# A per-batch scale for the expert's part, accumulating DMAs that begin behind the second x, and the additions of one group of W1 in a row

## The edit

The eight loads and squarings of all experts are gone. Instead SyncE loads the expert of the next batch into `e_stage` (`load_next_expert`), ScalarE squares it once per batch (`next_e_square`), its sum rides as a third column in the matmul `x_total`, and `x_scales` works out the expert's scale of that batch (`eh_scales`). The first expert's load stands ahead of the loads of the sums' first blocks; GpSimd starts its accumulating DMAs only when the second x has landed, and does the three of a group in a row, groups in the order 0, 1, 3, 2, where before those of groups 0 and 1 took turns. ScalarE's and VectorE's splits of the sums and of the experts in batch 1 move accordingly.

```diff
             def load_next_expert(b):
+
+                e = sp.value_load(idx[0:1, bass.ds(b, 1)], min_val=0, max_val=E - 1)
+                if first_full(b):
+                    sp.wait_ge(s_lo_done, s_order[0] + 1)
+                else:
+                    sp.wait_ge(next_e_squared, b - FULL)
+                sp.dma_start(e_stage[:, 0], we[bass.ds(e, 1)].rearrange("a p n -> (a p) n")).then_inc(next_e_loaded, 16)
+
             def full_batch(b, par, last=False):
 
+                if not last:
+                    load_next_expert(b + 1)
                 load_half(b, 0)
...
@@ SyncE, start
             load_w2(2)
+            load_expert(0, 0)
             load_s(0)
             load_s(1)
 
...
             load_w2(3)
-            load_expert(0, 0)
-            sp.dma_start(b2_sb[:, :], b2).then_inc(b2_loaded, 16)
 
             sp.wait_ge(w1_lo_done, 2)
             sp.dma_start(w1_again, w1[0]).then_inc(w1_reloaded, 16)
...
                 load_x(1, 1, k)
+            sp.dma_start(b2_sb[:, :], b2).then_inc(b2_loaded, 16)
             load_s(3)
 
             sp.wait_ge(w1_lo_done, D + 1)
             load_s(2)
             reload_w2(0)
+            load_expert(1, 1, D)
 
             sp.wait_ge(s_lo_done, s_order[3] + 1)
             sp.dma_start(x_raw[:, 0], x[0]).then_inc(first_x_again, 16)
-            load_expert(1, 1, D)
             reload_w2(1)
+            load_next_expert(FULL)
...
@@ GpSimd
-            for k in range(3):
-                add_s(0, k)
-                add_s(1, k)
-            for d in (3, 2):
+            pool.wait_ge(x_loaded[1], 64)
+            for d in S_ORDER:
                 for k in range(3):
                     add_s(d, k)
-            for e in range(E):
-                if e > 1:
-                    pool.wait_ge(all_e_squared, e - 1)
-                else:
-                    pool.wait_ge(s_lo_done, s_order[e] + 1)
-                nc.gpsimd.dma_start(e_stage[:, e % 2], we[e]).then_inc(all_e_loaded[e % 2], 16)
...
@@ ScalarE
+            def next_e_square(b):
+
+                act.wait_ge(next_e_loaded, 16 * (b - FULL) + 16)
+                act.wait_ge(x_all_done, b)
+                square(x_max[:, 2:3], e_stage[:, 0], e_stage[:, 0]).then_inc(next_e_squared, 1)
...
@@ ScalarE, full_batch
                 keep(b, 2, 2)
+                if not last:
+                    next_e_square(b + 1)
                 gelus(b, par, 2)
...
@@ ScalarE, second_batch
                 keep(b, 0, 1)
-                s_split(2)
+                s_split(1)
                 keep(b, 0, 2)
-                residual(b - 1, 1 - par)
                 gelus(b, par, 0)
-                e_square(1)
+                s_split(3)
                 last_gelus(b, par, 0)
 
                 keep(b, 1, 0)
                 h_split(b, par, 0)
+                e_square(1)
+                keep(b, 1, 1)
                 w2_s_split(0)
-                keep(b, 1, 1)
+                ht_split(b, par, 0)
+                keep(b, 1, 2)
+                residual(b - 1, 1 - par)
+                gelus(b, par, 1)
+                s_split(2)
+                last_gelus(b, par, 1)
...
@@ ScalarE, start
             w1_split(0, 0, 3)
-            s_split(0)
             for i in (P1, P2, P6):
                 x_split(1, 1, i)
             h_split(0, 0, 2)
             w2_split(2)
+            s_split(0)
             for i in (P5, P7, P4, P3):
                 x_split(1, 1, i)
-            s_split(1)
-            s_split(3)
             e_split(0, 2)
...
@@ VectorE, x_scales
-                if full(b) and not first_full(b):
+                if full(b):
+                    eh_scales(b, of[:, 2:3])
                     nc.vector.tensor_scalar(undo2[:, par], out_inv[:, :], inv[:, par, 1:2], None, ALU.mult)
...
+            def eh_scales(b, of):
+
+                base = 5 * (b - FULL)
+                nc.vector.tensor_tensor(eh_top[:, :], of, w2_top_all[:, :], ALU.max).then_inc(eh_step, 1)
+                dve.wait_ge(eh_step, base + 1)
+                power(root(eh_top[:, :], eh_step, base + 1), w_exps[:, :], out_inv[:, 1:2], eh_scale[:, :], TOP_SUMS,
+                      eh_step, base + 3)
...
@@ VectorE, second_batch
-                s_split(2)
+                s_split(1)
                 c22(b, 0)
+                s_split(3)
                 c12(b, 0)
...
                 finish(b - 1, 1 - par, 0)
-                e_split(b, 0)
-                e_split(b, 1)
-                c22(b, 1)
-                ht_split(b, 0, par)
                 finish(b - 1, 1 - par, 1)
+                s_split(2)
+                e_scales(b, par)
                 c12(b, 1)
...
@@ TensorE
             def x_total(b):
                 pe.wait_ge(x_max_done, b + 1)
+                if full(b):
+                    pe.wait_ge(next_e_squared, b - FULL + 1)
...
-                    if d == 1 and i == P2 and not full(b):
+                    if d == 1 and i == P7 and not full(b):
                         e_total(b)
-                    if d == 0 and i == P6 and first_full(b):
-                        pe.wait_ge(all_e_squared, E)
-
-                        total(all_e_tops, all_e_squares[:, :], False).then_inc(all_e_all_done, 1)
```

More of the change, by code:

```diff
@@ L125, in build @@
         w_max = sb("w_max", [P, D], BF16)
-        all_squares = sb("all_squares", [P, D + 2 + E], BF16)
-        w2_squares, e_squares, all_e_squares = all_squares[:, :D], all_squares[:, D:D + 2], all_squares[:, D + 2:]
+        all_squares = sb("all_squares", [P, D + 2], BF16)
+        w2_squares, e_squares = all_squares[:, :D], all_squares[:, D:D + 2]
         e_stage = sb("e_stage", [P, 2, HID], F32)
         first_x_max = sb("first_x_max", [P, KC], BF16)
-        x_max = sb("x_max", [P, 2], BF16)
+        x_max = sb("x_max", [P, 3], BF16)
         all_exps = sb("all_exps", [P, 4], I32)
@@ L135, in build @@
         singles = sb("singles", [P, 10], F32)
-        (gelu_warm, all_e_top, all_e_scale, h_slope, h_base, w1_top_all, first_top, w2_top_all, w2_scale, e_scale
+        (gelu_warm, eh_top, eh_scale, h_slope, h_base, w1_top_all, first_top, w2_top_all, w2_scale, e_scale
          ) = (singles[:, n:n + 1] for n in range(10))
@@ L153, in build @@
         w1_tops, w2_tops, first_x_tops = tops[:, 0:D], tops[:, D:2 * D], tops[:, 2 * D:2 * D + KC]
-        x_tops, e_tops, all_e_tops = tops[:, 12:14], tops[:, 14:15], tops[:, 16:16 + E]
+        x_tops, e_tops = tops[:, 16:19], tops[:, 14:15]
         xy = out_ps[:, 1].rearrange("p (j n) -> p j n", j=2)
-        late_x_tops = xy[:, 0, 0:2]
+        late_x_tops = xy[:, 0, 0:3]
         heads = out_ps[:, 0].rearrange("p (j n) -> p j n", j=2)
@@ L173, in build @@
         b2_loaded = sem("b2_loaded")
-        all_e_loaded = [sem("all_e_loaded_even"), sem("all_e_loaded_odd")]
+        next_e_loaded = sem("next_e_loaded")
         eh_loaded = sem("eh_loaded")
@@ L190, in build @@
         e_all_done = sem("e_all_done")
[L191 to L194, removed]
+        next_e_squared = sem("next_e_squared")
+        eh_step = sem("eh_step")
         first_step = sem("first_step")
@@ L470, in reload_w2, with load_next_expert @@
                 sp.dma_start(w2_s_sum, w2p[half]).then_inc(w2_reloaded, 16)
+            def load_next_expert(b):
+                e = sp.value_load(idx[0:1, bass.ds(b, 1)], min_val=0, max_val=E - 1)
[4 more added lines that the diff above has]
+                sp.dma_start(e_stage[:, 0], we[bass.ds(e, 1)].rearrange("a p n -> (a p) n")).then_inc(next_e_loaded, 16)
             def full_batch(b, par, last=False):
+                if not last:
+                    load_next_expert(b + 1)
                 load_half(b, 0)
@@ L620, in e_square @@
                 square(e_squares[:, b:b + 1], e_raw[:, :, :].rearrange("p d n -> p (d n)"), junk).then_inc(e_squared, 1)
-            def all_e_square(e):
-                act.wait_ge(all_e_loaded[e % 2], 16 * (e // 2) + 16)
-                square(all_e_squares[:, e:e + 1], e_stage[:, e % 2], e_stage[:, e % 2]).then_inc(all_e_squared, 1)
+            def next_e_square(b):
+                act.wait_ge(next_e_loaded, 16 * (b - FULL) + 16)
+                act.wait_ge(x_all_done, b)
+                square(x_max[:, 2:3], e_stage[:, 0], e_stage[:, 0]).then_inc(next_e_squared, 1)
             def s_split(d):
@@ L702, in eh_split @@
                 act.wait_ge(eh_loaded, 32 * half_number(b, half) + 32)
-                if first_full(b):
-                    act.wait_ge(all_e_scaled, 1)
                 group_free(act, b - 1, 2 * half + 1)
@@ L708, in eh_split @@
                                      eh_raw[:, :, 0:2].rearrange("p g k n -> p g (k n)"), ACT.Copy,
-                                     scale=all_e_scale[:, :]).then_inc(eh_hi_done, 1)
+                                     scale=eh_scale[:, :]).then_inc(eh_hi_done, 1)
             def s1_split(half):
@@ L728, in es_split @@
                                      eh_raw[:, :, 2:4].rearrange("p g k n -> p g (k n)"), ACT.Copy,
```

(58 more changed lines are left out.)

## The program it belongs to

```python
# x: (16, 512, 512); indices: (16,), each 0..7
# W1: (512, 2048), W2: (2048, 384), We: (8, 2048, 128)
h = gelu(einsum('bni,ih->bnh', x, W1) + b1)            # exact gelu
shared_x = einsum('bnh,ho->bno', h, W2) + b2           # 384 columns
expert_x = einsum('bnh,bhp->bnp', h, We[indices]) + be[indices][:, None, :]
out = x + concatenate([shared_x, expert_x], axis=-1)
```

## The kernel as it stood

| quantity | before |
| --- | --- |
| median of 3 executions | 1228.0 us (1225.23 to 1230.05) |
| profiled execution: its own time / span of the trace | 1225.61 us / 1223.8 us |
| busy PE / DVE / ACT, share of span | 98% / 86% / 66% |
| PE busy in 0 to 290 us / in 290 to 1223 us (933 us) | 271.4 us / 928.0 us |
| matmuls and granted TensorE clock, 42 to 46 us | 18, 1.00 |
| 46 to 50 us | 0, 0.99 |
| 50 to 54 us | 0, 0.50 |
| 54 to 58 us | 3, 0.50 |
| 58 to 62 us | 10, 0.50 |
| 62 to 66 us | 17, 0.80 |
| 66 to 70 us | 21, 1.00 |
| one small VectorE operation of `x_scales` (128x2 or 128x4) | 0.14 to 0.22 us |
| squaring of one expert on ScalarE, 128x2048 (x8, 122.9 to 172.8 us) | 1.90 us |
| from batch 2's first `keep` on, one batch | about 69.5 us |

### Profiler output for the unedited kernel

How to read it: one execution, slowest core, us unless ns; L and a number is a source line. 1 busy time by engine, 2 the same in 40 slices (tenths; PEclk the granted TensorE clock), 3 DMA queues, 4 the chain that set the end, 5 groups by cost and what they waited for, 6 DMA issues and landing times.

```text
span 1223.8 us, 26624 instructions
## 1 busy us (share of the span) xinstructions
PE 1199.3 (98%) x10445; PEld 1023.1 (84%) x10445; DVE 1057.0 (86%) x1437; ACT 801.7 (66%) x1066; POOL 15.1 (1%) x24
## 2 busy tenths in 40 slices
PE   9699999999999999999999999999999999999998
PEld 5245777888888888888888888888888888888887
DVE  7486778898999889889898899889898888998886
ACT  4586877676667657567676666657567566666653
POOL 0110000000000000000000000000000000000000
PEclk9899999999999999999999999999999999999999
DMA  8975531213112120210203102120221213012101
GB/s 338 268 175 187 187 120 35 70 36 104 36 36 70 69 69 35 76 62 35 69 35 103 35 35 69 69 69 35 70 68 34 69 35 103 35 34 69 70 35 36
DMA packets 41506, 97.28 MB, mean 79 GB/s; under 512 B 6112, under 2 KB 6368, under 8 KB 37984
## 3 DMA queue, kind: packets, MB, share of 16 engines
q1 hardware_dynamic: 38416, 80.51, 19.1%
q0 software_dynamic: 2880, 15.73, 5.3%
q10 hardware_dynamic: 144, 0.26, 0.1%
HBM read 79.71 MB, written 16.78 MB: 79 GB/s over the span
## 4 chain that ended last, share of the span: by engine, by line
PE 80%; DVE 11%; issue 3%; DMA 2%; ACT 2%; SPq 1%; DVEq 0%; ACTq 0%
PE banks L1657 13%; PE banks L1659 13%; PE banks L1658 13%; PE q_ps L1657 8%; PE q_ps L1659 8%; PE q_ps L1658 8%; PE out_ps L1657 6%; PE out_ps L1658 6%; PE out_ps L1659 6%; DVE h_ring L1011 2%; DMA x_raw<-x_dram 2%; DVE x_lo L1011 1%; DVE x_max L988 1%; DMA be_sb<-be_dram 1%; DVE w_lo L1011 1%
## 5 line engine op out<-in xcount | busy, mean ns | idle before, releaser
L1657 PE MATMUL banks<-x_hi,w_hi 128*128 128x256 f16 (+1 forms) x1704 | 467.1, 274 | 7.0 <-ACT kept L775 4.6
L1659 PE MATMUL banks<-x_hi,w_lo 128*128 128x256 f16 (+1 forms) x1704 | 467.0, 274 | 0.0
L1658 PE MATMUL banks<-x_lo,w_hi 128*128 128x256 f16 (+1 forms) x1704 | 467.0, 274 | 0.0
L1011 DVE SCALAR_TENSOR_TENSOR h_ring<-u,scale,h_ring 128x1536 f16<-128x1536 f32 (+2 forms) x125 | 261.0, 2090 | 27.5 <-ACT h_ring L655 21.3
L775 ACT ACTIVATE kept<-banks 128x512 f32<-128x512 f32 x180 | 106.1, 589 | 150.3 <-PE banks L1659 150.3
L1657 PEld LDWEIGHTS banks<-x_hi,w_hi 128*128 128x128 f16 x1704 | 166.7, 98 | 34.6 <-ACT kept L775 4.4
L1658 PEld LDWEIGHTS banks<-x_lo,w_hi 128*128 128x128 f16 x1704 | 166.7, 98 | 24.2 <-issue 0.3
L1659 PEld LDWEIGHTS banks<-x_hi,w_lo 128*128 128x128 f16 x1704 | 166.7, 98 | 21.9
L808 ACT ACTIVATE u<-u,b_sb,undo 128x512 f32<-128x512 f32 x120 | 91.1, 806 | 91.8 <-DVE u L1298 91.8
L655 ACT ACTIVATE h_ring<-u,scale 128x2048 f16<-128x2048 f32 x59 | 117.7, 1995 | 38.1 <-DVE u L1190 38.0
L1657 PE MATMUL q_ps<-h_ring,w_hi 128*128 128x256 f16 (+1 forms) x504 | 140.8, 279 | 0.0
(11 more groups left out here) (202 smaller groups left out, 2140.5 us busy)
## 6 DMA issues: line engine op xcount, KB each, us to landing
out_dram<-x_raw SPq DMA_DIRECT2D x62, 256.0 KB, 2.3
x_raw<-x_dram SPq DMA_DIRECT2D x60, 256.0 KB, 4.2
t_sum<-w2o_dram SPq DMA_DIRECT2D x28, 512.0 KB, 3.7
t_sum<-we_dram SPq DMA_DIRECT2D x28, 512.0 KB, 4.3
e_stage<-we_dram POOLq DMA_DIRECT2D x8, 1024.0 KB, 5.4
h_ring<-w_dram SPq DMA_DIRECT2D x3, 1024.0 KB, 8.9
h_ring<-first_dram SPq DMA_DIRECT2D x2, 1024.0 KB, 5.8
x_raw<-w_dram SPq DMA_DIRECT2D x2, 1024.0 KB, 15.8
```

Of the source, the lines that this page charges most:

```text
L1011: return nc.vector.scalar_tensor_tensor(to, of, s, hi, ALU.mult, ALU.subtract)
L1657: nc.tensor.matmul(ps, hi, v_hi, start=start, stop=False, skip_group_check=True)
L1658: nc.tensor.matmul(ps, hi, v_lo, start=False, stop=False, skip_group_check=True)
L1659: return nc.tensor.matmul(ps, lo, v_hi, start=False, stop=stop, skip_group_check=True)
```

## Measured

Run time went up by 0.67%.

The changed kernel takes 1237.35 us (median of 8 executions, 1233.97 to 1239.49), the kernel before, run beside it, 1229.36 us (8 executions, 1225.23 to 1230.59). The ratio is 1.0067, interval 1.0051 to 1.0084: slower by 8 us. The profiled execution took 1238.32 us, its span is 1236.5 us. The spans of the two profiles differ by 12.7 us, more than the medians, since the profiled execution of before lies 3.8 us under its median and that of after 1.0 us over.

What follows compares the result with a forecast made beforehand. The prediction took TensorE to be busy almost throughout, losing time at the start. Its terms, -11 - 2.6 - 1 + 4 + 2 = -8.6 us, gave about 1219 us, range 1209 to 1229.

Steps and rivals of the forecast that it cites:

- The gain at the start: At TensorE's wait for the second x's maximum: 11 of 11.9 us saved, plus about 2.6 us of lowered clock after it.
- The price of late sums: Additions take about 19 us a group, so ScalarE waits at the splits of groups 3 and 2; 4 us charged.
- The eight squarings: TensorE's waits on `kept`, 4.6 us in all, lose perhaps 1 us with the eight squarings gone.
- VectorE's six operations per batch: Steady part: about 1.1 us per batch just ahead of the next batch's first combination; 2 us charged over 14 batches.
- The way to end slower: Each batch pays nearly the whole 1.1 us and sums arrive 10 us or more late: about 1235 us; slower 0.12.
- ScalarE's squaring in every batch: On ScalarE, the 1.9 us squaring per batch should fit its idle time; nothing charged.

## Afterwards

### Why the prediction was wrong

The forecast was 1219 us, a gain; measured were 1237.35 us, a loss of 8 us (ratio 1.0067, interval 1.0051 to 1.0084), an outcome that had been given a chance of 0.12. The main cause: six VectorE operations on 128x1 elements that work out the expert's scale, now in every batch, take 1.0 us of VectorE's row at a place in the batch where TensorE has hardly any slack (0.3 us), and cost 0.87 us in each of the twelve batches measured, 10.5 us in all. With these six done for one batch only, and all else as changed, the kernel took 1226.1 us, 0.9994 of the kernel before. The second cause is of the same size, but falls once: a late sum of W1 gave back 11.8 of the 15.0 us that the start had gained.

- **The gain at the start: right.** The forecast saved 11 of the 11.9 us that TensorE stood still for the second x's maximum, and 2.6 us of half clock behind. The wait is gone, and ScalarE's first `keep` (its copy of a finished product out of TensorE's banks) comes 15.0 us earlier. x's load took 6.0 us to land instead of 18.7 us, was issued 5 us earlier, and VectorE began on its maximum at 39.8 us instead of 55.0 us. The hold on the additions had little part in it: without the hold x's load took 11.7 us, and TensorE waited 1.8 us there. What was left in that run is the earlier load of the expert and its index, whose read took SyncE 5 us between 26.9 and 32 us before, and the additions in a row instead of by turns; which of these does how much was not separated.

- **The price of late sums: the right mechanism, far too small.** The forecast charged 4 us for ScalarE waiting on the sum of group 3, expected at 97 us against a request at 91 us. It was wanted at 88.8 us and came at 99.96 us. TensorE stood still 11.1 us and ran at 0.50 of its clock until about 111 us. ScalarE's first `keep` of batch 1 was 15.0 us ahead of the kernel before (73.1 against 88.1 us), that of the next group, behind the wait, only 3.2 us (106.4 against 109.6 us): 11.8 us were given back. Three things went wrong in this term. ScalarE was 2.2 us earlier than taken. The sum was 3.0 us later: the additions of three groups took 62.3 us (37.6 to 99.96 us) instead of the 57 us of three times 19 us, though they began 2.4 us sooner. And of the wait of 6 us that the forecast's own times gave, only 4 us were charged and no half clock behind it, though the next `keep` stood behind the wait in ScalarE's fixed order. With two of the group's three additions left out, ScalarE did not wait, TensorE's wait there was 1.5 us, and the third x's maximum came 12.3 us earlier.

- **The eight squarings: no gain seen.** The forecast took 1 us off the waits of 4.6 us on `keep` in batch 1. They came to 4.4 us. The new order of VectorE's work there puts the third x's scale behind two lo splits and four additions, 157.4 us instead of 156.0 us although the engine had begun the lo split of h before them 2.7 us earlier, and ScalarE waited 6.7 us for it; TensorE waited 3.9 us and lost some clock. Putting the scale back in its place took 1.3 us off TensorE's wait and 1.3 to 2.6 us off this stretch. In that run ScalarE still waited 2.7 us for the four additions, which stand behind the expert's two lo splits; whether these make up the rest was not tried.

- **VectorE's six operations per batch: seen, priced at a sixth.** The forecast had them at 1.1 us a batch, near the 1.0 us measured, and charged 2 us over 14 batches, 0.14 us in each. The measured price is 0.87 us a batch. It also took the shorter way: it looked at VectorE's first combination of the next batch, where TensorE had waited 0.4 us four times. There TensorE lost only 1.4 us more. The other 8.7 us were lost one step earlier, where TensorE needs a `keep` that stands behind ScalarE's last hi splits of x, which wait for VectorE's sums `t_sum`. The profile before held the answer: VectorE's timeline had no gap between the scales and `t_sum`, ScalarE waited 0.6 us for `t_sum` in twelve batches, and its `keep` was done 0.3 us ahead of the matmul that needed it. A delay put ahead of a chain without a gap arrives less the slack at its end: 0.73 us at this place in most batches.

- **The way to end slower came true.** The forecast named it: each batch pays nearly the whole 1.1 us and the sums come 10 us late, about 1235 us. Its own terms give more: 1228 us less 14.6 us of gains, plus 15.4 us for 14 batches and 10 us for the sums, is about 1239 us.

- **ScalarE's squaring in every batch: free, as forecast.** With the squaring and the load of 1 MB that feeds it done only once, the kernel took 1236.9 us and 74.4 us a batch, the same as with both in every batch.

What adds up: the maximum of each x is searched once a batch, and of the 12.7 us between the two profiled spans, 11.2 us come from the fourth maximum on (10.5 us over twelve batches and 0.7 us behind), 2.9 us between the third and fourth, and 1.4 us are gained before. With the additions not held back, the third x's scale in its old place and the six operations done for one batch only, the time was 1219.7 us, 0.9935 of the kernel before (0.9909 to 0.9961): the gain at the start is real, and these three spent it and more. What share of the 2.9 us is the order and what the clock was not settled, nor was it tried to bring the splits of group 3 to a later place.

The small operations agree with the Trainium skill, "VectorE: DVE Perf Modes", section "The TRN2 errata": an operation that reads SBUF carries a fixed cost, and many small tiles pay it each. Here one on 128x1 elements takes 0.15 us and one on 128x512 takes 0.69 us. Its formula for a float32 tensor_tensor, carried down to one column, gives an estimate of 0.158 us; the trace has 0.15 us, and 0.18 to 0.19 us from start to start where each waits for the one before.

### What to carry to other kernels

Before adding operations to an engine that is 86% busy, follow its timeline from the place of insertion to the next thing that the bound engine waits for; if there is no gap on the way, nearly every microsecond counts once per iteration, however small the operation (here 0.87 us of 1.0 us). When a wait on a DMA stands in an engine's fixed order, charge its whole length plus what the clock loses, and compare the landing time with the time of the request after all that gets faster, since a gain upstream moves the request and not the DMA. And when several parts of a change act at different stages, time marks that occur once per iteration split the result between them at once.

### What the runs showed of the hardware

Accumulating DMAs took longer than plain ones from the same queue. In the changed kernel those of 1 MB took 8.1 to 9.6 us, those of 512 KB 5.5 to 5.9 us and those of 256 KB 4.2 to 4.3 us (one 7.3 us), against a median of 5.4 us for the plain loads of 1 MB that GpSimd issued in the kernel before. The two kinds did not always meet the same traffic, but one of 512 KB and one of 256 KB, issued at 46.3 and 52.1 us with no other load under way, still took 5.6 and 4.3 us. The Trainium skill, "DMA: Bandwidth & Descriptors", section "Anatomy of one DMA — SWDGE (gpsimd) path", gives 2.0 us plus the bytes at 436 GB/s, an estimate of 4.4 us for 1 MB and 2.6 us for 256 KB; here the accumulating ones took about twice and 1.6 times that, and the measurements decide.

The granted clock fell after short idle stretches too: behind TensorE's 3.9 us of waiting in batch 1 the matmuls of 128x256 came 0.21 us apart instead of 0.11 us for about 5 us, and the mean clock from 160 to 180 us was 0.83. With the third x's scale in its old place the wait was 2.6 us, and the clock still stood at 0.50 from 160 to 162 us; behind a wait of 2.5 us near 122 us in the kernel before it stayed at 1.00.
